# One transformer layer on 8 cores: score tiles in three two-bank slots of PSUM, one bank for small jobs, and a new order of matmul groups and late tiles

**Profiler page.** How to read it: one execution, slowest core, us unless ns; L and a number is a source line. 1 busy time by engine, 2 the same in 40 slices (tenths; PEclk the granted TensorE clock), 3 DMA queues, 4 the chain that set the end, 5 groups by cost and what they waited for, 6 DMA issues and landing times.

```text
span 195.0 us, 3891 instructions; the slowest of 8 cores (190.1 to 195.0 us)
## 1 busy us (share of the span) xinstructions
PE 156.0 (80%) x1544; PEld 81.4 (42%) x1544; DVE 114.0 (58%) x346; ACT 122.1 (63%) x158; POOL 48.6 (25%) x68
## 2 busy tenths in 40 slices
PE   0049099948899997939999999999897886889782
PEld 0049055934344442313233355533342333349661
DVE  3069957897641998962102154880158089747892
ACT  3001032387766787836999956799846989981081
POOL 6789800783000001659910000030001000000100
PEclk9999957999999999988999999999999999999996
DMA  5997960000000000000000000000000000000031
GB/s 63 172 194 97 211 155 0 5 0 0 0 3 2 0 3 0 5 0 0 3 0 0 3 3 0 0 3 0 3 0 0 3 0 2 3 0 3 0 121 40
DMA packets 3601, 5.37 MB, mean 28 GB/s; under 512 B 1056, under 2 KB 2592, under 8 KB 3584
## 3 DMA queue, kind: packets, MB, share of 16 engines
q1 hardware_dynamic: 2912, 4.04, 9.1%
q0 software_dynamic: 384, 0.79, 2.9%
q10 hardware_dynamic: 288, 0.30, 1.3%
HBM read 4.34 MB, written 0.79 MB: 26 GB/s over the span
## 4 chain that ended last, share of the span: by engine, by line
PE 47%; DVE 21%; ACT 19%; DMA 5%; issue 5%; ACTq 0%; DVEq 0%
PE ps_o L1004 19%; ACT probs L593 14%; PE ps_s L975 10%; DMA gelu<-in_L_tok_segm_table 5%; PE ps_s L1045 4%; PE ps_j L1045 4%; ACT gelu L603 3%; PE ps_j L1055 2%; PE ps_j L1071 2%; DVE h_all L685 2%; DVE stack L784 2%; PE ps_j L1060 2%; DVE rn L653 1%; DVE qk_n L769 1%; DVE wn L650 1%
## 5 line engine op out<-in xcount | busy, mean ns | idle before, releaser
L593 ACT ACTIVATE probs<-ps_s 128x1024 f32<-128x1024 f32 x96 | 91.2, 1035 | 20.9 <-PE ps_s L975 20.5
L1004 PE MATMUL ps_o<-probs,v_sb 128*32 128x256 f32 x768 | 58.6, 395 | 4.3 <-issue 3.2
L975 PE MATMUL ps_s<-qT,kT 64*128 64x256 f16 (+1 forms) x288 | 36.2, 313 | 4.7 <-ACT probs L593 3.8
L1004 PEld LDWEIGHTS ps_o<-probs,v_sb 128*32 128x32 f32 x768 | 17.3, 109 | 25.8 <-issue 19.3
L535 POOL TENSOR_TENSOR h_all<-h_all,b_row 128x384 f32<-128x384 f32 (+1 forms) x3 | 3.8, 1267 | 83.5 <-DVE xq L851 83.5
L975 PEld LDWEIGHTS ps_s<-qT,kT 64*128 64x128 f16 x288 | 10.3, 94 | 32.8 <-ACT probs L593 19.2
L517 POOL TENSOR_TENSOR stack<-qk_n,stack 128x384 f16<-128x384 f32 x6 | 5.9, 991 | 33.8 <-DVE stack L778 32.6
L817 DVE COPY o_sb<-ps_o 128x256 f32<-128x256 f32 (+1 forms) x9 | 4.6, 510 | 12.6 <-PE ps_o L1004 12.6
L942 PE MATMUL ps_o<-cen,wqk_nat 96*96 96x96 f32 x8 | 1.6, 377 | 12.5 <-DMA wqk_nat<-in_L_attn_qkv_weight 12.5
L573 ACT ACTIVATE hnT<-ps_j 96x256 f32<-96x256 f32 x5 | 1.9, 376 | 14.1 <-PE ps_j L1038 14.0
L949 PE MATMUL ps_j<-ident 128*128 128x128 f32 x72 | 10.6, 303 | 0.0
(11 more groups left out here) (150 smaller groups left out, 240.0 us busy)
## 6 DMA issues: line engine op xcount, KB each, us to landing
w_nat<-in_L_ffn_w SPq DMA_DIRECT2D x2, 576.0 KB, 8.3
h_all<-in_positions SPq DMA_DIRECT2D x2, 384.0 KB, 9.7
gelu<-in_L_ffn_alpha_a SPq DMA_DIRECT2D x1, 384.0 KB, 6.0
out<-h_all SPq DMA_DIRECT2D x1, 384.0 KB, 2.4
out<-h_all SPq DMA_DIRECT2D x2, 192.0 KB, 2.2
gelu<-in_L_tok_segm_table ACTq DMA_DIRECT2D x1, 288.0 KB
wqk_nat<-in_L_attn_qkv_weight SPq DMA_DIRECT2D x1, 288.0 KB
wv<-in_values_weight_t SPq DMA_DIRECT2D x1, 144.0 KB
```

Source lines behind the costliest of these rows:

```text
L593: nc.scalar.activation(probs[:, u % PROBS, 2 * pair:2 * pair + 2], ps_s[:, 2 * pair:2 * pair + 2], ACT.Exp, scale=SCORE_SCALE).then_inc(ex ...
L975: last = mm(to, kT[rows, head // 2, m * P:(m + 1) * P], qT[rows, head // 2, first:first + width], start=True, stop=True)
L1004: last = mm(ps_o[32 * j:32 * (j + 1), columns], v_sb[:, m, (GH * group + j) * VE:(GH * group + j) * VE + 2 * D], src, start=(n == 0 and ha ...
```

**Old kernel.**

| what | value |
|---|---|
| time, median of 3 executions | 197.25 us (196.72 to 198.21) |
| the profiled execution: span of its slowest core | 195.0 us (cores 190.1 to 195.0) |
| PE (TensorE matmul) busy | 156.0 us, 80% |
| ACT (ScalarE) busy | 122.1 us, 63% |
| DVE (VectorE) busy | 114.0 us, 58% |
| the 96 exponentials (L593) | 91.2 us busy; ACT idle before them 20.9 us, 20.5 of it for scores (L975) |
| head matmuls (L1004), score matmuls (L975) | 58.6 us, 36.2 us busy |
| PE idle before a score group, for an exponential | 3.8 us in all, between 40 and 172 us |
| the chain that ended last, by engine | PE 47%, DVE 21%, ACT 19%, DMA 5%, issue 5% |

**Computes.**

```python
h = token_table[x] + segm_table[mask] + positions              # 1024 x 192 for each core
q, k, v = split(layernorm(h) @ qkv_weight.T)                   # 12 heads of 16
q = layernorm(q, over each head) * D**-0.5 ; k = layernorm(k, over each head)
...
attn = softmax(einsum('bhnd,bhmd->bhnm', q, k))                # 12 x 1024 x 1024
h = h + einsum('bhnm,bhmd->bhnd', attn, v) @ proj_weight.T
...
xq = round(clip(layernorm(h) / mean(alpha_a1), -8, 7))
x1 = clip(gelu((xq @ wq1.T) * alpha_w1 * mean(alpha_a1) + b1), -10, 10)      # 768 hidden
hq = round(clip(x1 / mean(alpha_a2), -8, 7))
out = h + (hq @ wq2.T) * alpha_w2 * mean(alpha_a2) + b2
```

**Modification.** Scores go into three slots of two banks, by turns, and a score group waits for the exponential three back in that ring; two neighbouring X jobs of the hidden layer take a slot of the same ring. The other jobs between the units have one bank, so each waits for the copy-out of the one before. In a unit both score groups come first, then the early jobs, then both head groups, then the late jobs. In the first 24 units a head group is one matmul of 512 columns for each head in place of two of 256. The late tiles' jobs are spread differently over the lines, and for late tiles VectorE copies the q and k projection out (`j`) before ScalarE squares it from the copy.

```diff
@@ -43,6 +43,7 @@
 PER_PASS = 4
 PROBS = 4
 HEADS_BEHIND = 2
+SLOTS = 3
 BUSY = 2
 EPS = 1e-5
 ROOT_STEPS = 3
@@ -102,57 +103,57 @@
 
 
 PLAN = """
-/ k1 k2 E1 q4 A5
-/ w3 E2 r4 A6
-/ k3 E3 B5 q5 A7
-/ r5 B6 q6 C4
-/ r6 B7 q7 C5
-/ r7 S44 C6
-/ C7 v4 w4 k4 v5 w5 k5
-/ v6 w6 k6
-/ E4 v7 w7 k7
-/ E5 E6
-/ E7 n4 u4 z4 n5 u5 z5
-/ n6 u6 z6 n7 u7 z7 c Q0
-/ D4
-/ D5
-/ D6
-/ D7
-/
+/ k1 E1 j4 k2 A5
+/ q4 w3 E2 A6
+k3 E3 / r4 B5 j5
+A7 / q5 B6 j6
+C4 / r5 q6 B7 j7
+C5 / r6 q7
+C6 / r7
+S44 C7 / v4 w4 k4
+E4 / v5 w5 k5
+E5 / v6 w6 k6
+E6 / v7 w7 k7
+E7 / n4 u4 z4
+/ n5 u5 z5
+D4 / n6 u6 z6
+D5 / n7 u7 z7
+D6 /
+D7 / c Q0
 /
 /
 /
 / W0
 / W1
-/ W2
-/ Q1
-/
-/
-/ F0 F1
-/ F2 G0 F3 G1
-/ H0 G2 H1 G3
-/ H2 H3 l0
-/ m02
-/ m22
-/ I0 I1
-/ I2 I3
-/ b0
+/ W2 Q1
 /
 /
 /
-/ F4 F5
-/ G4 G5 H4 H5
+F0 / F1
+F2 / G0
+F3 / G1
+H0 / G2
+H1 / G3
+H2 / H3
+/ l0
+/ m02
+/ m22
+I0 / I1
+I2 / I3
+/ b0
+F4 / F5
+G4 / G5
+H4 / H5
 / l1 m42
-/ I4 I5
-/ X00 X01 X02 h h X03 W3 x001 X04 h h x011 X05 X10 W4 x021 X11 X12 x031 X13 X14 X15 W5 g0 g1
-/ d d x042 b1
-/ d x102 
+I4 / I5
+/ X00 X01 W3 X02 X03 h h X04 X05 W4 x001 h h x011 X10 X11 x021 X12 X13 W5 x031 X14 X15 g0 g1
+/ x042 b1
+/ d x102
 / x122 x142
-/ h
-/ h h h
+/
 """
 TAIL = """
-h a F6 F7 Y0 G6 G7 Y2 H6 H7 l2 d d d d d m62 Y4 d d I6 I7 y0 y2 y4 b2 g2
+h h h h a F6 F7 Y0 G6 G7 Y2 H6 H7 l2 d d d d d m62 Y4 d d I6 I7 y0 y2 y4 b2 g2
 X20 X21 X22 X23 X24 X25 d d d d x202 x222 x242 Y6 y6
 """
 
@@ -184,9 +185,8 @@
     for u, line in enumerate(lines):
         early, late = line.split("/")
         due = max(2 * (u - HEADS_BEHIND + 1) - done, 0)
-        first = due // 2 if done % (2 * PER_PASS) else 0
         done += due + late.split().count("h")
-        yield f"s {'h ' * first}{early} s {'h ' * (due - first)}{late}"
+        yield f"s s {early} {'h ' * due}{late}"
 
 
 NUMBERS = dict.fromkeys("shd", 0)
@@ -197,13 +197,32 @@
 BY_ACT = {(k, t) for k in "AC" for t in range(TH)} | {("A", 4)} | {("D", 0), ("D", 2)} | {("G", 6), ("G", 7), ("I", 6)}
 
 
+def ring_items():
+
+    return [(kind, at) for kind, at in WORK if kind == "s" or kind == "X" and at[1] % 2 == 0]
+
+
+RING = ring_items()
+
+
+def slot_of(item):
+
+    return RING.index(item) % SLOTS
+
+
+def three_back(item):
+
+    n = RING.index(item) - SLOTS
+    return RING[n] if n >= 0 else None
+
+
 def jobs():
 
 
 
     found, turn = {}, 0
     for part, work in enumerate((FIRST_WORK, WORK, LAST_WORK)):
-        banks = 7 if part == 2 else 3
+        banks = (3, 1, 7)[part]
         for kind, at in work:
             if kind not in PE_JOBS + "d":
                 continue
@@ -211,6 +230,8 @@
                 found[kind, at] = 7
             elif kind == "B" and at[0] < TH:
                 found[kind, at] = 3 + at[0]
+            elif kind == "X" and part == 1:
+                found[kind, at] = 1 + 2 * slot_of((kind, (at[0], at[1] // 2 * 2))) + at[1] % 2
             else:
                 found[kind, at] = turn % banks
                 turn += 1
@@ -224,6 +245,10 @@
 
     earlier = list(BANK)[:list(BANK).index(job)]
     return next((other for other in reversed(earlier) if BANK[other] == BANK[job]), None)
+
+
+EARLY_JOBS = [job for job in BANK if job in FIRST_WORK]
+LATE_JOBS = {job for job in BANK if job in LAST_WORK}
 
 
 def place(job):
@@ -307,9 +332,9 @@
         kind_rows = rows_f[:, KINDS * C:(KINDS + 2) * C].rearrange("p (t c) -> p t c", t=2)
         tok_rows = o_nat
 
-        ps_s = ctx.enter_context(nc.psum_tensor("ps_s", [P, GH, NQ], F32))
+        ps_j = ctx.enter_context(nc.psum_tensor("ps_j", [P, NQ], F32))
+        ps_s = ctx.enter_context(nc.psum_tensor("ps_s", [P, 2 * SLOTS, NQ], F32))
         ps_o = ctx.enter_context(nc.psum_tensor("ps_o", [P, NQ], F32))
-        ps_j = ctx.enter_context(nc.psum_tensor("ps_j", [P, 3, NQ], F32))
 
         idx_loaded, seg_loaded, rows_loaded = (sem(n) for n in ("idx_loaded", "seg_loaded", "rows_loaded"))
         wqk_loaded, wv_loaded, wp_loaded, scales_loaded, w1_loaded, w2_loaded = (
@@ -350,7 +375,7 @@
 
         def bank(job, dt=F32):
             n = BANK[job]
-            ps = ps_j[:, n] if n < 3 else ps_s[:, n - 3] if n < 7 else ps_o[:]
+            ps = ps_j[:] if n == 0 else ps_s[:, n - 1] if n < 7 else ps_o[:]
             return ps if dt == F32 else ps.bitcast(dt)
 
         def copies(kind, t):
@@ -370,7 +395,7 @@
             return xqT[:, :, here], bank(job, BF16)[0:KC, 0:2 * P].rearrange("p (k n) -> p k n", k=2)
 
         def centred_psum(k):
-            return (ps_j[:, 2] if k else ps_o[:])[0:KC, 0:2 * C]
+            return (ps_s[:, 1] if k else ps_o[:])[0:KC, 0:2 * C]
 
         def high_done(t, n):
 
@@ -574,11 +599,15 @@
 
             def square(t):
 
-                act.wait_ge(job_mm["B"], t + 1)
-                if t >= 4:
+                if t < TH:
+                    act.wait_ge(job_mm["B"], t + 1)
+                    src = bank(("B", (t,)))[:, 0:2 * C]
+                else:
+
+                    act.wait_ge(job_out["B"], t - TH + 1)
                     act.wait_ge(summed, t - 3)
-                ps = bank(("B", (t,)))[:, 0:2 * C]
-                nc.scalar.activation(squares[:, t % 4], ps, ACT.Square).then_inc(squared, 1)
+                    src = qk_out[:, t - TH]
+                nc.scalar.activation(squares[:, t % 4], src, ACT.Square).then_inc(squared, 1)
 
             def high_part(t, n):
 
@@ -590,7 +619,8 @@
 
                 act.wait_ge(scores_mm, n + 1)
                 u, pair = divmod(n, 2)
-                nc.scalar.activation(probs[:, u % PROBS, 2 * pair:2 * pair + 2], ps_s[:, 2 * pair:2 * pair + 2],
+                slot = 2 * slot_of(("s", n))
+                nc.scalar.activation(probs[:, u % PROBS, 2 * pair:2 * pair + 2], ps_s[:, slot:slot + 2],
                                      ACT.Exp, scale=SCORE_SCALE).then_inc(exp_done, 1)
 
             def gelu_out(g, j):
@@ -742,11 +772,14 @@
             def first_norm(t):
                 ts(hn[:, t], h_all[:, t], mv[:, t, 0:1], rn[:, t:t + 1], ALU.subtract, ALU.mult).then_inc(hn_ready, 1)
 
+            def take_qk(t):
+
+                dve.wait_ge(job_mm["B"], t + 1)
+                nc.vector.tensor_copy(qk_out[:, t - TH], bank(("B", (t,)))[:, 0:2 * C]).then_inc(job_out["B"], 1)
+
             def squares_sum(t):
 
                 dve.wait_ge(squared, t + 1)
-                if t >= TH:
-                    nc.vector.tensor_copy(qk_out[:, t - TH], bank(("B", (t,)))[:, 0:2 * C]).then_inc(job_out["B"], 1)
                 nc.vector.tensor_reduce(vq[:, t], squares[:, t % 4].rearrange("p (g d) -> p g d", d=D),
                                         X, ALU.add).then_inc(summed, 1)
 
@@ -805,7 +838,7 @@
 
             def head_outputs(p):
 
-                dve.wait_ge(heads_mm, 2 * PER_PASS * (p + 1))
+                dve.wait_ge(heads_mm, PER_PASS * (p + 1))
                 _, group, first, n = pass_of(p * PER_PASS)
                 dst = o_sb[:, group, first:first + n]
                 src = ps_o[:, 0:n]
@@ -920,7 +953,7 @@
                 else:
                     if kind in "eT" and at[0] == TB // 2 - 1:
                         continue
-                    does = {"e": add_rows, "T": add_tokens, "t": first_stats, "N": first_norm, "r": squares_sum,
+                    does = {"e": add_rows, "T": add_tokens, "t": first_stats, "N": first_norm, "j": take_qk, "r": squares_sum,
                             "W": weights_out, "F": divide_heads, "H": add_attention, "l": second_roots,
                             "Y": scale_result, "y": add_result}
                     if kind in does:
@@ -948,30 +981,41 @@
                 for _ in range(BUSY):
                     mm(to[:, 0:P], ident[:], ident[:], start=True, stop=True)
 
+            def evacuated(item):
+
+                kind, at = item
+                if kind == "s":
+                    pe.wait_ge(exp_done, at + 1)
+                else:
+                    pe.wait_ge(*out_of((kind, (at[0], at[1] + 1))))
+
             def scores(n):
                 u, pair = divmod(n, 2)
                 p, group, first, width = pass_of(u)
                 wide = width == NQ
-
-                if n < 2:
-
-                    pe.wait_ge(scaled[0], 2 * n + 2)
-                    pe.wait_ge(scaled[1], 2 * n + 2)
+                slot = 2 * slot_of(("s", n))
+
                 if n == 0:
                     for t in range(TH):
                         pe.wait_ge(*out_of(("D", (t,))))
+
+                    for b in (1, 2):
+                        pe.wait_ge(*out_of([job for job in EARLY_JOBS if BANK[job] == b and job[0] != "d"][-1]))
+                elif n < SLOTS:
+
+                    pe.wait_ge(scaled[0], 2 * n)
+                    pe.wait_ge(scaled[1], 2 * n)
+                else:
+                    evacuated(three_back(("s", n)))
                 if pair == 0 and p in (0, HG):
                     pe.wait_ge(*out_of(("E", (p // HG * TH + u % PER_PASS,))))
                 if u % PER_PASS == 0 and pair == 0 and p == 2 * HG:
```

(25 more changed lines are left out.)

**Outcome.** Change in run time: +1.6%.

The changed kernel takes 200.24 us (median of 4 executions, beside 197.11 us for the kernel before on the same chip): 1.0155 times as long, 95% interval 1.0124 to 1.0186. The slowest core's span is 198.0 us (195.0 before).

What follows compares the result with a forecast made beforehand. From 46 to 172 us TensorE and ScalarE were taken to share the limit. From 197.25 us, 7.2 for grouping and 1 for the third slot came off and 2 for the single bank was added: about 191 us, range 186.5 to 196.5.

Steps and rivals of the forecast that it cites:

- 7.2 us for putting groups together: Attention units: ending the alternation of score and head groups saves TensorE 0.24 us in about 30 of 48 units, at most 7.2 us.
- The limit of ScalarE: Attention units, 46 to 172 us: ScalarE needs 2 x 1.03 = 2.06 us a unit for its two exponentials.
- 1 us for the third slot: Attention units: a second ready score tile evens out jobs; TensorE's 3.8 us of waits for exponentials are mostly slack, giving 1 us.
- fall by 8 us: Attention units: of the 20 us in which ScalarE waits for scores, about 8 us were expected back.
- 2 us for the single bank: Jobs between units: some four adjacent pairs wait for VectorE to empty the bank, 0.55 us per kT copy, 2 us in all.
- My strongest way to the slower side: Single job bank: busy VectorE empties it late, forty jobs wait 0.3 us each, 12 us, giving about 201 us; slower 0.16.

**Why the prediction was wrong.**

The prediction was 191.0 us, in a range of 186.5 to 196.5 us, with 0.70 for faster by over 1%. Measured were 200.2 us against 197.1: slower by 1.55%.

**The main cause.** The cheaper grouping saved 1.1 us, and the rest of the change cost 4.2. That rest has two halves, each of which loses time alone. One is the trade in PSUM: a third score slot, which the X jobs use too, for two of the three job banks. The other is the new order of the jobs, with VectorE's copies of the q and k projection (the j copies, which three of the four kernels here have, all but the 196.0 us one). The times, each with the cheaper grouping:

| us | two slots, three job banks | three slots, one job bank |
|---|---|---|
| old order of jobs | 196.0 | 214.6 |
| new order | 207.0 | 200.2 |

In the old order the trade costs 18.6 us, because a job that stands directly behind another waits until VectorE has copied that one out of the only bank: TensorE's idle time in front of jobs was 25 us, against 3 us with three banks. (The 214.6 us kernel differs from the 196.0 us one in the j copies and in the place of the X jobs too; that the bank is what costs is read from its waits.) The new order, one job to a place, takes 14.4 us of that back, but it has waits of its own: 12.5 us of idle time in front of jobs, against 3.2 us in the kernel before.

They lie in two places. Up to exponential 28 the changed kernel loses 4.7 us, and that is the order with its j copies, not the bank: with two slots and three job banks restored it took 10.4 us from exponential 1 to 7 and 29.9 from there to 28, against 10.6 and 29.9 in the changed kernel and 8.0 and 27.8 before. About 1.5 us of it goes with TensorE's granted clock, which was 0.66 to 0.82 from 50 to 55 us on the five cores that took 10.6 us and more, and 1.00 on the three that took 9.2. Around the GELUs it loses another 4.4 us, and this too is the order: with the old order on the same slots and bank the section took 20.8 us, against 24.8 changed and 20.4 before. There a projection behind the attention (H5) comes a line later, and the transpose of tile 4 for the hidden layer (I4) stands between the score and head groups, so VectorE's chain of roots and norms lies open as a hole of 4.0 us, and TensorE's granted clock falls to half around it and again from 165 us on. Filler matmuls in those idle stretches held the clock at 1.00 and brought the kernel to 197.8 us: keeping the clock up there gave back 2.4 us of the 3.1 us by which the change was slower.

**The first step that failed: 7.2 us for putting groups together.** I took 0.24 us a unit, from two pieces of the chain of waits, times 30 units where the chain lay on TensorE. The grouping done alone saved 1.1 us (197.1 to 196.0 us), which is 6.1 of the 9.2 us by which the forecast was off. Two things were wrong. The price was too high: TensorE's busy time fell by 3.5 us in all, 0.07 us for each of the 48 units. And its waits for exponentials rose by 2.9 us (3.8 to 6.7): with two slots TensorE comes to the next exponential sooner, and the head group that used to stand between the two score groups no longer fills that wait; the run does not tell these apart. The limit of ScalarE was misread too: its two exponentials do not need 2.06 us a unit, since back to back they start 0.90 us apart, at 1.03 us for the record of one. Before, ten in a row took 9.35 us, under 1.9 us a unit:

```profile
91.53 9.35 ACT L593 ACTIVATE probs<-ps_s 128x1024 f32<-128x1024 f32 x10 [0.31 <-PE ps_s L975]
```

**The second: 1 us for the third slot.** I called TensorE's waits for exponentials slack and gave the slot 1 us. With slot, single bank and the X jobs' ring slots undone together, in the same order of jobs, the kernel took 207.0 us against 200.2: 6.7 us. Ahead of the GELUs it was 2.0 us; the other 5.2 us lie in the stretch with the X jobs and the half clock, so how much of them is the slot stays open. ScalarE's wait for scores did not fall by 8 us, as I forecast, but rose from 20.5 to 26.7 us.

**The third: 2 us for the single bank.** I counted pairs of jobs side by side, at one copy each. In the new order the waits for the bank are indeed small: the largest group, behind the copies of k, is 1.3 us. What I left out is what a job waits for besides the bank: its operand. Moving the E jobs (the transposes of k) in front of the head groups left 5.3 us of waits for the low part of k, and I4 waited 4.0 us; with the E jobs behind the head groups, 2.0 us were left and exponentials 7 to 28 took 28.1 us in place of 29.9. My strongest way to the slower side named VectorE as the engine, 201 us as the time, and the bank as the mechanism. The engine was right. The mechanism was right for the old order only, where it cost more than the 12 us that I gave it, and that the time came so near was luck.

**What I did not see at all: two things that nearly cancel.** Before, TensorE idled for 3.2 us at 82.7 us, marked "issue": its head groups waited for a copy of `ps_o` that stood behind the long block of constants in VectorE's order. The new order moves the constants five lines later, and the section from exponential 28 to 85 is 6.5 us shorter; with two slots in the new order it is still 4.5 us shorter. The kernels that kept the old place of the constants kept the hole: 3.1 us with the grouping alone, 4.3 us with the old order on the single bank. That the constants are most of these 4.5 us is read from the traces; a kernel with only them moved was not run. Against it stands the half clock in the late stage. The profile before had a case of it, behind just this hole: the 16 head matmuls took 1.78 us in place of 1.00, and the clock from 85 to 90 us was 0.66.

```profile
85.91 1.78 PE L1004 MATMUL ps_o<-probs,v_sb 128*32 128x256 f32 x16 [3.24 <-issue]
```

```profile
85.00:90.00 5.00, 4.09 (x34) 1.68 (x34) 1.83 (x4) 0.97 (x1) 4.75 (x4) 0.66 0.00 0
```

**What to carry to other kernels.**

When a buffer is traded (banks for a slot), price each side by a section of the trace, with the engine that would starve, and check each moved job for its operand as well as for its bank: what another engine still has to compute between the producer and the new place. A saving on one engine can come back as waiting for another (2.9 of 3.5 us here), so look at what its cheaper groups would wait for next. Where two parts of a change lean on each other, time each alone and both together: here each alone lost, by 18.6 and 11.0 us, and both together lost 4.2. And in a reordering look for idle stretches of TensorE that were filled before: behind one of 4.0 us, and in another run behind one of 1.4 us, the matmuls ran at half the clock, and matmuls that nobody reads were cheaper than that.

**What was not expected of the hardware.**

The clock differed from core to core in one execution of the same program. From 50 to 55 us five cores of the changed kernel had a clock of 0.66 to 0.82 and took 10.6 to 10.8 us from exponential 1 to 7; the other three had 1.00 and took 9.2 us. So about 1.5 us of this section went with the clock, at the same program on every core. Why the clock fell on some cores and not on others, no run here shows.
